# Splitting the attention weights later in the patch stage of a fused early-fusion transformer block

### Which function is being tuned?

```python
z = layernorm(patches) ; z = z @ W_proj + b_proj ; z = layernorm(z)      # 32 x 36 x 768 -> 256
h = concat([cls, z]) + pos_emb ; h = concat([h, txt])                    # 32 x 69 x 256
q, k, v = (einsum('bsd,hpd->bhsp', layernorm(h), w) + b for w, b in ...) # 16 heads of 64
attn = softmax(q @ k.T / 8, axis=2) ; h = h + concat_heads(attn @ v) @ l_w.T + l_b
h = h + moe(layernorm(h))   # top-2 of 8 experts, capacity 690, gelu(x @ c_fc) @ c_proj
```

### Which lines change?

On SyncE's queue the loads of weight pieces 3, 4 and 5 go from ahead of the first row moves to behind those of tile 2 (piece 3) and tile 4 (pieces 4 and 5), and the last three text loads go ahead of tile 4's row moves. GpSimd takes the root of a tile's rows ahead of the root of the patches two tiles on, adds up the positions at tile 0, and splits its pieces 0 and 1 at tiles 6 and 7. VectorE splits piece 0 at tile 3, piece 1 after the patch stage and piece 2 after the first maximum. ScalarE takes piece 3 at tile 5, piece 4 after the first two Q/K/V units, piece 5 after unit 0, and the output weights (loaded at tile 6) after units 1 and 2.

```diff
@@ SyncE
-            load_wq(3)
             for run in TEXT_RUNS:
                 load_text(run, slice(0, 1), s_text)
-            load_wq(4)
             move_rows(0)
-            load_wq(5)
             move_rows(1)
             load_text(TEXT_RUNS[0], slice(1, GROUPS), s_texts)
             load_text(TEXT_RUNS[1], slice(1, GROUPS), s_texts)
             move_rows(2)
+            load_wq(3)
             move_rows(3)
-            move_rows(4)
             for run in TEXT_RUNS[2:]:
                 load_text(run, slice(1, GROUPS), s_texts)
+            move_rows(4)
+            load_wq(4)
+            load_wq(5)
             for i in range(5, PT - 1):
                 move_rows(i)
@@ GpSimd
             for i in range(PT):
+                root_rows(i)
                 if i + 2 < PT:
                     root_patches(i + 2)
-                root_rows(i)
                 if i >= 2 and i % 2 == 0:
                     scale_odd(i - 1)
-                if i in (1, 3):
-                    low_wq(i // 2)
-                if i == 2:
+                if i == 0:
                     pool.wait_ge(s_pos, 16 * (len(POS_RUNS) + len(SHIFT_RUNS)))
                     pool.tensor_tensor(pos_sb[:, :, :], pos_sb[:, :, :], pos_in[:, :, :], ALU.add).then_inc(s_summed, 1)
+                if i in (6, 7):
+                    low_wq(i - 6)
@@ ScalarE
                 if i < NOW:
                     high_wq(i)
-                if NOW < i <= 6:
-                    high_wq(i - 1)
+                if i == 5:
+                    high_wq(3)
...
-                if i == 4:
+                if i == 6:
                     act.dma_start(wl_raw, w_l.rearrange("(k p) n -> p k n", p=128)).then_inc(s_wll, 16)
-                if i >= PT - 2:
-                    act.wait_ge(s_wll, 16)
-                    w = slice((i - PT + 2) * 4, (i - PT + 3) * 4)
-                    act.activation(wl_hi[:, w, :], wl_raw[:, w, :], ACT.Copy).then_inc(s_wl_hi, 1)
...
             put_exp(Step(-1), UNITS - 1)
+            high_wq(4)
@@ ScalarE, unit(m)
                 if m + LEAD < ALL:
                     put_qkv(m + LEAD, 2)
+                if m == 0:
+                    high_wq(5)
+                if m in (1, 2):
+                    high_wl(m - 1)
@@ VectorE
-                if 1 <= i <= NOW:
-                    low_wq(i - 1)
+                if i == 3:
+                    low_wq(0)
...
+            low_wq(1)
             take_max(Step(0), 0)
+            low_wq(2)
```

More of the change, by code:

```diff
@@ L1029, in _, with high_wl @@
             put_exp(Step(-1), UNITS - 1)
+            high_wq(4)
+            def high_wl(h):
+                act.wait_ge(s_wll, 16)
+                w = slice(h * PAIRS // 2, (h + 1) * PAIRS // 2)
+                act.activation(wl_hi[:, w, :], wl_raw[:, w, :], ACT.Copy).then_inc(s_wl_hi, 1)
             def take_rows():
```

### What does the profiler show before the change?

How to read it: one execution, slowest core, us unless ns; L and a number is a source line. 1 busy time by engine, 2 the same in 40 slices (tenths; PEclk the granted TensorE clock), 3 DMA queues, 4 the chain that set the end, 5 groups by cost and what they waited for, 6 DMA issues and landing times.

```text
span 679.9 us, 16684 instructions
## 1 busy us (share of the span) xinstructions
PE 656.5 (97%) x6464; PEld 624.4 (92%) x6464; DVE 503.0 (74%) x1160; ACT 311.5 (46%) x686; POOL 249.3 (37%) x332
## 2 busy tenths in 40 slices
PE   8899999999999999999999988999999999999994
PEld 6788899999998999999999988999999999999994
DVE  6968877988987888888896985775757484757561
ACT  4564445545445454454554464543525252625330
POOL 8864010220401203102023346563545545354513
PEclk9899999999999999999999999999999999999998
DMA  8841000000000000000000322645344334343202
GB/s 276 260 102 34 1 2 19 8 16 16 19 19 1 20 19 20 18 2 19 19 18 16 108 66 53 182 119 136 97 90 115 80 103 96 100 93 93 31 9 23
DMA packets 33550, 42.83 MB, mean 63 GB/s; under 512 B 7607, under 2 KB 27097, under 8 KB 33487
## 3 DMA queue, kind: packets, MB, share of 16 engines
q1 hardware_dynamic: 20031, 27.72, 13.0%
q0 software_dynamic: 11280, 11.59, 9.6%
q10 hardware_dynamic: 2176, 2.64, 1.3%
HBM read 32.77 MB, written 10.25 MB: 63 GB/s over the span
## 4 chain that ended last, share of the span: by engine, by line
PE 69%; DVE 16%; issue 4%; DMA 3%; SPq 3%; POOL 2%; ACT 2%; POOLq 0%; DVEq 0%
PE pair L1735 11%; PE pair L1736 11%; PE pair L1737 11%; PE lone L1735 7%; PE lone L1737 6%; PE lone L1736 6%; PE pair L1849 4%; PE ct_ps L1859 4%; PE vt_ps L1836 3%; SPq L501 2%; PE lone L2064 2%; DVE vals L1271 2%; DVE zsum L1261 2%; DVE top L1252 2%; DVE expo L1255 2%
## 5 line engine op out<-in xcount | busy, mean ns | idle before, releaser
L898 POOL DMA_INDIRECT out<-yrow,held x48 | 75.1, 1566 | 98.2 <-DVE yrow L1687 89.9
L1135 ACT ACTIVATE act_f<-pair 128x384 f32<-128x384 f32 (+1 forms) x120 | 48.7, 455 | 73.8 <-PE pair L1737 73.8
L1735 PE MATMUL pair<-xe_hi,fc_hi 128*128 128x384 f32 (+1 forms) x256 | 82.0, 320 | 0.0
L1736 PE MATMUL pair<-xe_lo,fc_hi 128*128 128x384 f32 (+1 forms) x256 | 81.7, 319 | 0.0
L1737 PE MATMUL pair<-xe_hi,fc_lo 128*128 128x384 f32 (+1 forms) x256 | 81.6, 319 | 0.0
L968 ACT ACTIVATE expo<-expo 69x552 f32<-69x552 f32 x64 | 42.5, 664 | 59.2 <-DVE expo L1255 58.5
L954 ACT ACTIVATE qkv<-pair,bq_sb 128x276 f32<-128x276 f32 x97 | 47.2, 486 | 33.0 <-PE pair L1737 32.6
L954 ACT ACTIVATE qkv<-lone,bq_sb 128x276 f32<-128x276 f32 x95 | 46.1, 485 | 33.6 <-PE lone L1737 33.4
L879 POOL DMA_INDIRECT held<-token_rows,found_ix x45 | 53.4, 1186 | 21.7 <-issue 12.4
L1735 PE MATMUL pair<-xT_hi,wq_hi 128*128 128x276 f32 x194 | 59.8, 308 | 0.0
L1735 PE MATMUL lone<-xT_hi,wq_hi 128*128 128x276 f32 x190 | 58.5, 308 | 0.4 <-DVE z_row L1197 0.4
(11 more groups left out here) (298 smaller groups left out, 1986.8 us busy)
## 6 DMA issues: line engine op xcount, KB each, us to landing
raw_fc<-c_fc SPq DMA_DIRECT2D x8, 1024.0 KB, 5.8
raw_pj<-c_proj SPq DMA_DIRECT2D x8, 1024.0 KB, 6.2
raw<-w_qkv SPq DMA_DIRECT2D x6, 512.0 KB, 10.5
out<-h SPq DMA_DIRECT2D x8, 276.0 KB
token_rows<-sent POOLq DMA_DIRECT2D x7, 285.7 KB, 7.2
raw<-patches SPq DMA_DIRECT2D x3, 384.0 KB, 4.8
raw<-patches ACTq DMA_DIRECT2D x3, 384.0 KB, 7.3
raw<-w_l ACTq DMA_DIRECT2D x1, 1024.0 KB, 7.6
```

The costliest lines, as they stand in the source:

```text
L898: pool.indirect_dma_start(out, bass.IndirectOffsetOnAxis(ap=xg[p][0:n, t, D:D + 1].bitcast(U32), axis=0), yrow[p][0:n, t, :], None, bounds ...
L1135: gelu = act.activation(act_f[f % 2][:, a:b], pair[f % 2][:, h, 0:b - a], ACT.Gelu)
L1735: pe.matmul(dst, l_hi, r_hi, start=(first and n == 0), stop=False)
L1736: pe.matmul(dst, l_hi, r_lo, start=False, stop=False)
```

### What were the times without the change?

| what | value |
|---|---|
| median of 3 runs | 678.59 us (677.46 to 682.66) |
| profiled execution: its time, its span | 681.78 us, 679.9 us |
| mean granted TensorE clock | 0.992 |
| busy share of the span | TensorE 97%, VectorE 74%, ScalarE 46%, GpSimd 37% |
| DMA over the span | 42.83 MB, mean 63 GB/s |

### Faster or slower?

| what | before | after |
|---|---|---|
| median | 678.78 us (677.46 to 682.66, 4 runs) | 691.96 us (690.83 to 693.35, 4 runs) |
| profiled execution: time, span | 681.78, 679.9 us | 691.31, 689.6 us |
| mean granted TensorE clock of it | 0.992 | 0.987 |

The account below looks back on a forecast made before the run. The prediction took TensorE as nearly full in the patch stage, with tile 8 held 5 us by tile 4's late row moves. Part of that overlaps the start of Q, K and V, leaving +4.5 us: 683 us, range 675.5 to 691.

Parts of the forecast that it names:

- a change within 1%: For the whole kernel's time, the outcome given the highest chance, 0.58, against 0.36 for slower and 0.06 for faster.
- VectorE's relief alone: Patch stage: taking 3.35 us out of tiles 1 to 3 would by itself shorten the stage by 2 to 3 us.
- tile 8 is held by tile 4's row moves: Patch stage's end: tile 8 may write z_row only once tile 4's moves land, so about 51.5 us, 5 us later.
- SyncE's start at 25.8 us comes hardly earlier: SyncE's queue: its start at 25.81 us hangs on GpSimd's z_row at 25.09, now behind a 1.6 us root of patches.
- the loads ahead cost some 0.5 us of issue each: SyncE's queue: one weight and three text loads add 2 us, so tile 4's moves issue at 45.8 us at the earliest.
- the moves land only when the texts do: SyncE's queue: tile 4's moves probably land only with the texts ahead, issued at about 41.8 us, landing at about 51.
- The rival, 676 us with no queueing behind the texts: Patch stage: moves don't queue behind texts, tile 8 isn't held, stage gains 2 to 3 us; no separate chance given.

### Why was the prediction right in direction and too small?

The kernel became 13.2 us slower in its median (691.96 against 678.78), or 11 us by the ratio of 1.0162, where 4.5 us were predicted: 683 us, with a range from 675.5 to 691. The median lies 1 us above that range, and the outcome held likeliest, a change within 1%, did not come. The main cause is that loads and row moves on SyncE's queue come too late for engines that run their programs in order. Two such places make up 7.5 us of the 13 (6.3 of 11 by the ratios): ScalarE stands 8.1 us at its copy of weight piece 3, whose load now waits behind tile 2's row moves, and VectorE stands 4.8 us at z_row of tile 8, the last patch tile, whose buffer comes free only when tile 4's row moves have landed; those moves now wait behind three text loads, one of them slow to issue. With both put back the kernel took 684.5 us. The prediction had the second place and missed the first; that its size came near to what the second alone costs is the part of it that was right for its reason.

- **That VectorE's relief alone is worth 2 to 3 us: too high, and not shown as a gain of the kernel.** With piece 3, tile 4's moves and GpSimd's order all put back, the first maximum started at 48.77 us instead of 50.12, 1.35 us sooner. The change took three weight pieces, 3.35 us, out of VectorE's early tiles and put one back at tile 3, yet VectorE was busy 9.42 us in 20:30, against 9.66 in the kernel before, and 9.50 against 8.74 in 30:40. Why no more came of it is open. Even that gain was lost at once: ScalarE then waited 5.35 us for weight piece 4, and the kernel took 682.6 us.
- **That tile 8 is held by tile 4's row moves: right.** It is the step that gave the direction. The text loads ahead of those moves, as the only change to the kernel before, cost 5.4 us (685.22 against 679.77 us, ratio 1.0085), with a wait of 4.93 us at that z_row, which started at 52.20 us; the prediction had 51.5. In the changed kernel it started at 57.06, later by ScalarE's stall as well.
- **That SyncE's start at 25.8 us comes hardly earlier: right.** GpSimd's z_row of tile 1 starts at 25.72 us instead of 25.09. GpSimd's new order cost more than was said: with the old order put back beside piece 3's load and tile 4's moves, SyncE started these moves at 24.97 us instead of 26.93, and tile 6's z_row started at 39.05 instead of 41.55.
- **That the loads ahead cost some 0.5 us of issue each: mis-sized.** The weight load took 0.52 us, as said, but the three text loads took 4.18 us of SyncE's queue in the changed kernel. They took 4.04 us in the one before too, so its trace already had that number. Of this the load of 32 rows takes over 3 us, right behind one of 23 rows. Tile 4's moves were all issued at 49.8 us instead of the predicted 45.8.
- **That the moves land only when the texts do: it fits, but most of the delay is at the issue.** With the text loads ahead as the only change, the texts landed at about 51.3 us, as was said (51), and the last of the moves at 52.1. What does it is one load of 23 rows: cut into 16 and 7 rows, with the same bytes in the same place, the moves begin to be issued at 41.70 us instead of 44.94, the wait of 4.93 us is gone and the kernel takes 680.67 us, level with the kernel before (ratio 1.0006, 0.9979 to 1.0033). The Trainium skill's page "DMA: Bandwidth & Descriptors", section "Why a DMA increments its semaphore by 16 and not by 1", says that a copy is split over the largest number of DMA engines, up to 16, that divides the slowest dimension of both its sides. By that rule 23 rows go by one engine, 32 and 16 rows by 16 and 7 rows by 7; the measured issue of all text loads in 1.57 us instead of 4.12 agrees, while no run here shows the engines one by one.
- **What was missed: ScalarE's own queue.** The prediction counted piece 3's load only as 0.5 us of issue and never asked who waits for it. ScalarE's copy stands in its program at tile 5, ahead of the copies for the next patches, and was reached at about 31.8 us, while the load is issued at 36.07 and lands at 39.9. TensorE lost 6.6 us there. With only tile 4's moves put back this wait stayed at 6.5 us and the kernel took 688.2 us. With only piece 3 put back, the last group's x, near the end of the attention, came 5.6 us sooner but the median only 1 us, 690.98; what kept its end late is open. Tile 4's row moves also landed later with the stall: 7.9 us after the issue of the last of them began, and 4.3 us after it with piece 3 put back, though they were issued at nearly the same time. The stall had pushed ScalarE's 1 MB load of the output weights onto them, from 35.84 to 41.97 us; that this is the reason was not tested.
- **What was missed: the clock.** Around each of TensorE's two long waits its granted clock fell to the lower level: its mean was 0.68 in 40:50 and 0.84 in 50:60, where it was 1.00 in both before. A matmul of 276 columns then started every 0.23 us instead of every 0.13, and from tile 8's z_row to the first maximum the changed kernel took 6.22 us instead of 3.79.
- **The rival, 676 us with no queueing behind the texts: fell**, on the 4.8 us wait at tile 8.

That the 1 MB of weight pieces 4 and 5 issued behind the moves holds them up was tested and fell: one tile later, the wait at tile 8 was still 4.0 us and the kernel took 693.99 us. Of the 5 us that stay with piece 3's load and tile 4's moves put back, the part in the patch stage is GpSimd's order: with that put back as well, the first maximum started at 48.77 us instead of 54.26, though the median fell only from 684.5 to 682.6 us. The part behind the stage is by the trace the late piece 4 (ScalarE waits 5.35 us for it, TensorE 3.7 us for ScalarE); no run put that piece back beside the rest. Putting the output weights' load back instead of GpSimd's order left 683.0 us and the first maximum at 53.5.

### What carries over to other kernels?

When a load is moved back on a queue, list for every engine the first instruction that waits for it and when that engine reaches it: in an in-order program a copy that isn't urgent (piece 3 was needed only by the third unit) blocks the urgent ones behind it. The price of what is put ahead of a short transfer is read from the issuing queue's own timeline, where three text loads showed 4.04 us, and not from the usual price of one issue. Relieving a busy engine need not pay: here three weight pieces (3.35 us) out of VectorE's early tiles, and one put back, gave 1.35 us at best, and the next late load took that back. So look for the wait that ends last.

### What did the runs show of the hardware?

- A load of 23 rows (161 KB in pieces of 1 KB for each group) was issued in 0.25 us, and the load of 32 rows behind it then took 3.3 us to issue, where a text load usually takes 0.43 us. The row moves behind both began 3.2 us later than with the 23 rows cut into 16 and 7, where no text load took longer than 0.51 us to issue.
- In the changed kernel TensorE was idle from 36.2 to 42.8 us and from 52.3 to 57.6, and its granted clock was 0.50 (1.2 GHz) in 40:46 and in 58:63, so it ran its first 4 to 6 us behind each wait at the lower level. Such a wait costs more than its length: in the kernel before with the texts ahead, tile 8's z_row started 5.9 us later and the first maximum 8.3.
